# Cross-attention: score operands laid out as q high twice with k high and low, and maximum and q low with ones and k high

## The chip, the cores and the metric

The kernel runs on one core of one Trainium2 chip. The metric is the device time of one execution in microseconds (us): the median of the runs shown.

## The reference, cut to what matters

A pre-norm decoder layer on x (16, 224, 512): causal self-attention, cross-attention over a context (16, 750, 512), and a quantised gated feed-forward, each added to x. The change touches the cross-attention alone:

```
q = rmsnorm((layernorm(x) @ wq.T).reshape(B, 224, 16, 64), q_norm_w)
k = rmsnorm((ctx @ wk.T).reshape(B, 750, 4, 64), k_norm_w)
v = (ctx @ wv.T).reshape(B, 750, 4, 64)
scores = einsum("bkgqd,bksd->bkgqs", q, k)      # 4 query heads share a key head
out = softmax(scores) @ v
x = x + out @ wo.T
```

## The kernel before, in words

[...] So an operand is split into a high part, what its copy to F32R keeps, and a low part, the rest; a product of two such operands is high times high, low times high and high times low.

`cross_attention` works batch by batch (16 of them), and each batch in 8 units u of two query heads (one key head serves two units). One unit is one slot of the order of work. For a unit:

- Rough scores (`rough_scores`, L1250, four per unit: two heads by two halves of the queries, m0 to m3): two products of 512 and 238 columns give the scores of 112 queries against 750 keys in `max_bank`. DVE reduces each to a negated maximum (`maximum`, L1447). There is one such bank, so each rough product waits for the maximum before it.
- Spread (`spread_max`, L1260, "x"): a product with a unit matrix lays the four columns of maxima out as 4 rows of 448 in a bank of `piece_bank`. DVE multiplies them with a mask into rows of the score operand (`shift`, L1453), so that the score product subtracts the maximum itself.
- Scores (`scores`, L1267, s0 to s5): for 125 keys and 448 queries, two products accumulate in one of two score banks. ScalarE takes the exponential into a ring of 8 (`exponent`, L1358). The score product t waits for exponential t - 2.
- Values: PE multiplies the exponentials with v (w0 to w5); GpSimd adds the six tiles up (`add_exponentials`, L1528, a1 to a5); PE sums over partitions (z); ScalarE takes a reciprocal (n), DVE refines it and divides (`quotients`, L1462: L1464, L1465, L1467), and the result is split into high and low (l).

Operands of the score products before: `qs`, 128 rows, rows 0 to 63 q high, rows 64 to 127 q low; `k_high`, 128 rows, k high twice; together high times high and low times high in one product. The second product has 68 rows: `k_low` with k low in rows 0 to 63 and ones in rows 64 to 67, against `q_max[u % 2]`, whose rows 0 to 63 are a copy of q high for the two heads of the unit (L1456), and rows 64 to 67 the maxima (L1458). The copy stands in `shift`, ahead of the wait for the spread product.

Beside the units, each slot does pieces of preparation for this and the next batch, listed by hand in `PIECES` (L1042): kv is a projection of 125 rows of context, km and kr the statistics of keys, ks scaled keys, kt the turning of keys (3 for each half of the key heads), qt the turning of the queries of one unit, wo the output product, sv values. kt 3 to 5 stand in slot 0, kt 0 to 2 (for the next batch) in slot 6, qt in slots 1 to 7. For kt and qt, PE transposes into a bank of `piece_bank`, ScalarE copies it to the high part (`high_k` L1343, `high_q` L1352), DVE makes the low part (`low_k` L1432, `low_q` L1440), and then the bank is free for the next piece but one.

Each engine works through its own list in the order that `ORDER` (L1060) sets, and DVE in that of `DVE_ORDER` (L1062). m and x in a slot are those of the next unit:

```
ORDER = ("m0 a5 s0 l0 p0 s1 m1 w3 w4 w5 a1 p1 m2 s2 p2 s3 a2 z0 m3 n0 s4 a3 p3 s5 a4 x "
         "p4 w0 w1 w2 p5").split()
DVE_ORDER = "m0 l0 m1 p0 m2 p1 m3 p2 x n0 p3 p4 p5".split()
```

`first` prepares batch 0 with nothing beside it; `constants` (L1492) fills masks and ones.

Of the kernel before, what the change touches and what calls it, by code (L numbers as in the profile page):

```python
# [8 lines left out]
F32R = mybir.dt.float32r  # L9
I16 = mybir.dt.int16  # L10
I32 = mybir.dt.int32
ALU = mybir.AluOpType
ACT = mybir.ActivationFunctionType
# [3 lines left out]
P = 128  # L17
BATCH, SEQ, D = 16, 224, 512
TQ = SEQ // 2
NQ = SEQ // TQ  # L20
KD = D // P
CTX = 750
# [11 lines left out]
def at(b, per, n):  # L34

    return b * per + n


def wait(eng, sem, value):

    if isinstance(value, int) and value <= 0:
        return
    eng.wait_ge(sem, value)
# [28 lines left out]
def bits(ap):  # L72

    return ap.bitcast(F32)
# [646 lines left out]
XH, XD = 16, 64  # L721
KVH = 4
# [223 lines left out]
CW = 125  # L946
CT = CTX // CW
KVW = KVH * XD
KROWS = XD + 4


def cross_attention(nc, ident, ctx_t, qn, x1, wkv_t, wo_t, norm_w, x2, NB=BATCH):
# [14 lines left out]
    with semaphores(nc) as new_semaphore, ExitStack() as ctx:  # L967
        def sb(name, shape, dt=F32):
            return ctx.enter_context(nc.sbuf_tensor("b_" + name, shape, dt))
# [4 lines left out]
        def sem(name):  # L974
            return new_semaphore("b_" + name)
# [9 lines left out]
        k_weight = sb("k_weight", [P, 1])  # L985
# [4 lines left out]
        square = sb("square", [CW, KVH, XD])  # L990
        mean_sq = sb("mean_sq", [CW, CT * KVH])
        k_root, newton = sb("k_root", [CW, CT * KVH]), sb("newton", [CW, CT * KVH])
        k_high = sb("k_high", [P, KVH, CTX], F32R)
        k_low = sb("k_low", [KROWS, KVH, CTX], F32R)
        v = sb("v", [CW, CT, KVH, XD])
        ones = sb("ones", [CW, XD])
        q2 = [sb(f"q2_{i}", [TQ, NQ, 2, 2, XD]) for i in range(4)]
        qs = sb("qs", [P, XH, SEQ], F32R)
        q_max = [sb(f"q_max{i}", [KROWS, 2, SEQ], F32R) for i in range(2)]
        neg_max = sb("neg_max", [TQ, 4], F32R)  # L1000
        eye4 = sb("eye4", [TQ, 4, TQ], F32R)
        own_tile = sb("own_tile", [4, 4, TQ])
# [9 lines left out]
        max_bank = ctx.enter_context(nc.psum_tensor("b_max", [P, 1024], F32))  # L1012
        score_bank = [ctx.enter_context(nc.psum_tensor(f"b_score{i}", [P, 512], F32)) for i in range(2)]
        pv_bank = [ctx.enter_context(nc.psum_tensor(f"b_pv{i}", [P, 512], F32)) for i in range(2)]
        piece_bank = [ctx.enter_context(nc.psum_tensor(f"b_piece{i}", [P, 512], F32)) for i in range(2)]
# [11 lines left out]
        kt_done, kt_high, kt_low = sem("kt_done"), sem("kt_high"), sem("kt_low")  # L1027
        qt_done, qt_high, qt_low = sem("qt_done"), sem("qt_high"), sem("qt_low")
        rough_done, max_done = sem("rough_done"), sem("max_done")
        spread_done, shift_done = sem("spread_done"), sem("shift_done")  # L1030
        score_done, exp_done = sem("score_done"), sem("exp_done")
# [79 lines left out]
        BANK = {}  # L1111
# [88 lines left out]
        def _(pe):  # L1200
# [49 lines left out]
            def rough_scores(b, u, s):  # L1250

                h, q, j = 2 * u + s // 2, s % 2, u // 2
                pe.wait_ge(qt_low, at(b, 8, u + 1))
                pe.wait_ge(kt_high, at(b, 6, 3 * (j // 2) + 3))
                wait(pe, max_done, at(b, 32, 4 * u + s))
                for c0, c1 in ((0, 512), (512, CTX)):
                    m = pe.matmul(max_bank[0:TQ, c0:c1], qs[:, h, q * TQ:(q + 1) * TQ], k_high[:, j, c0:c1], start=True, stop=True)  # L1257
                m.then_inc(rough_done, 1)

            def spread_max(b, u, _):  # L1260
# [6 lines left out]
            def scores(b, u, t):  # L1267

                j, cols = u // 2, slice(t * CW, (t + 1) * CW)
                pe.wait_ge(shift_done, at(b, U, u + 1))  # L1270
                pe.wait_ge(kt_low, at(b, 6, 3 * (j // 2) + 3))
                wait(pe, exp_done, at(b, 48, 6 * u + t - 1))
                bank = score_bank[t % 2][0:CW, 0:2 * SEQ]
                pe.matmul(bank, k_high[:, j, cols], qs[:, 2 * u:2 * u + 2, :].rearrange("p h t -> p (h t)"), start=True, stop=False)  # L1274
                pe.matmul(bank, k_low[:, j, cols], q_max[u % 2][:, :, :].rearrange("p h t -> p (h t)"), start=False,  # L1275
                          stop=True).then_inc(score_done, 1)

            def weigh_values(b, u, t):

# [39 lines left out]
        def _(act):  # L1319
            own = Own(act, own_act)  # L1320
# [22 lines left out]
            def high_k(b, n):  # L1343
                half, c = n // 3, n % 3
                act.wait_ge(kt_done, at(b, 6, n + 1))
                if n % 3 == 0:
                    wait(act, score_done, at(b - 1, 48, 24 * half + 24))
                act.activation(k_high[:, 2 * half:2 * half + 2, 2 * c * CW:2 * (c + 1) * CW],
                               piece_bank[BANK[("kt", n)]][:, 0:4 * CW].rearrange("p (j t) -> p j t", j=2), ACT.Copy,
                               scale=k_weight[:, 0:1]).then_inc(kt_high, 1)  # L1350

            def high_q(b, n):  # L1352
                act.wait_ge(qt_done, at(b, 8, n + 1))
                wait(act, score_done, at(b - 1, 48, 6 * n + 6))
                act.activation(qs[:, 2 * n:2 * n + 2, :], piece_bank[BANK[("qt", n)]][:, 0:2 * SEQ].rearrange("p (h t) -> p h t", h=2),
                               ACT.Copy).then_inc(qt_high, 1)

            def exponent(b, u, t):  # L1358
# [46 lines left out]
        def _(dve):  # L1405
            own = Own(dve, own_dve)
# [25 lines left out]
            def low_k(b, n):  # L1432
                half, c = n // 3, n % 3
                dve.wait_ge(kt_high, at(b, 6, n + 1))
                sel = (slice(0, XD), slice(2 * half, 2 * half + 2), slice(2 * c * CW, 2 * (c + 1) * CW))
                bank = piece_bank[BANK[("kt", n)]]
                dve.scalar_tensor_tensor(k_low[sel], bank[0:XD, 0:4 * CW].rearrange("p (j t) -> p j t", j=2),
                                         k_weight[0:XD, 0:1], bits(k_high[sel]), ALU.mult, ALU.subtract).then_inc(kt_low, 1)

            def low_q(b, n):  # L1440

                dve.wait_ge(qt_high, at(b, 8, n + 1))
                low = qs[XD:P, 2 * n:2 * n + 2, :]
                dve.tensor_tensor(low, piece_bank[BANK[("qt", n)]][XD:P, 0:2 * SEQ].rearrange("p (h t) -> p h t", h=2), bits(low),
                                  ALU.subtract).then_inc(qt_low, 1)

            def maximum(b, u, s):  # L1447
                dve.wait_ge(rough_done, at(b, 32, 4 * u + s + 1))
# [3 lines left out]

            def shift(b, u, _):  # L1453

                wait(dve, score_done, at(b, 48, 6 * (u - 1)))
                dve.tensor_copy(q_max[u % 2][0:XD, :, :], bits(qs[0:XD, 2 * u:2 * u + 2, :]))  # L1456
                dve.wait_ge(spread_done, at(b, U, u + 1))
                dve.tensor_tensor(q_max[u % 2][XD:KROWS, :, :].rearrange("p h t -> p (h t)"),  # L1458
                                  piece_bank[BANK[("x", u)]][0:4, 0:2 * SEQ], own_tile[:, :, :].rearrange("p s t -> p (s t)"),
                                  ALU.mult).then_inc(shift_done, 1)  # L1460

# [30 lines left out]
            def constants():  # L1492

                dve.memset(ones[:, :], 1.0)
                dve.memset(bits(k_low[XD:KROWS, :, :]), 1.0)
                dve.tensor_copy(eye4[:, :, :], ident[0:TQ, None, 0:TQ].broadcast_to([TQ, 4, TQ]))
                dve.tensor_copy(own_tile[:, :, :], ident[0:4, 0:4, None].broadcast_to([4, 4, TQ]))
                dve.wait_ge(w_in, 64)
                own.done(dve.tensor_tensor(k_weight[:, :], weights[:, 0:1], weights[:, 1:2], ALU.mult))
# [960 lines left out]
```

## Time and profile before

| | |
|---|---|
| median of 3 runs | 3953.65 us (3951.05 to 3955.84) |
| profiled execution | 3957.29 us, span 3954.8 us |
| busy over the span | PE 3238.0, PEld 2360.8, DVE 2597.3, ACT 1834.1, POOL 1315.5 us |
| cross-attention | from about 1197 to 2970 us of the span |

PE is TensorE, PEld its weight loads, DVE VectorE, ACT ScalarE, POOL GpSimd. Times in rows are us from the start of the span, unless marked as ns. In a row of the timeline the first number is the start and the second the duration; brackets give how long the engine stood idle before it and what released it. xN merges N like instructions. A busy PE is modelled and is not PE at its peak.

### The profile page before, as it was taken

What the parts mean: (1) busy time and instruction counts of PE and PEld (TensorE: products, weight loads), DVE (VectorE), ACT (ScalarE), POOL (GpSimd) and SP (SyncE); (2) the same over time, 40 slices, a digit from 0 to 9 for tenths busy, and PEclk for the clock granted to TensorE, in tenths of its full rate; (3) what the DMA queues carried; (4) which work ended last, traced back from release to release, by engine and by line L of the source; (5) the groups of instructions that cost most, each with busy time, mean ns of one, the idle gap of its engine ahead of it and who ended that gap; (6) DMA issues with size and microseconds to landing.
All of it is one profiled execution on the core that took longest, in us unless ns stands there. A gap on an engine that the chain in (4) does not pass through costs nothing. (4 is left out here: it accounts for less than half of the span.)

```text
span 3954.8 us, 61545 instructions
## 1 busy us (share of the span) xinstructions
PE 3238.0 (82%) x17440; PEld 2360.8 (60%) x17440; DVE 2597.3 (66%) x4543; ACT 1834.1 (46%) x4273; POOL 1315.5 (33%) x1166
## 2 busy tenths in 40 slices
PE   3777778786976999999999999999992999991499
PEld 2555666564764666666666666666651788771387
DVE  5666667674664766666666776766665665777853
ACT  2545445453443444444444444444443334766763
POOL 1223223231333555555555555555550110000000
PEclk9899898897997999999999999999995999996799
DMA  1000100001333111111111111111104445778874
GB/s 57 24 15 28 28 28 14 28 24 51 112 120 82 30 40 32 43 44 36 44 41 41 40 34 44 38 32 44 39 12 191 136 157 177 256 276 325 295 258 156
DMA packets 289129, 343.48 MB, mean 87 GB/s; under 512 B 137760, under 2 KB 162336, under 8 KB 287776
## 3 DMA queue, kind: packets, MB, share of 16 engines
q1 hardware_dynamic: 284608, 320.40, 25.7%
q0 software_dynamic: 4320, 20.97, 1.4%
q14 instruction: 145, 1.19, 0.1%
q8 instruction: 56, 0.92, 0.1%
HBM read 228.04 MB, written 113.25 MB: 86 GB/s over the span
## 5 line engine op out<-in xcount | busy, mean ns | idle before, releaser
L1451 DVE TENSOR_REDUCE b_neg_max<-b_max 112x1 fp32r<-112x750 f32 x512 | 480.2, 938 | 425.8 <-PE b_max L1257 422.2
L1537 POOL TENSOR_TENSOR b_summed<-b_summed,b_expo 125x448 f32<-125x448 f32 x512 | 623.3, 1217 | 379.6 <-ACT b_expo L1364 353.1
L1364 ACT ACTIVATE b_expo<-b_score 125x448 f32<-125x448 f32 x768 | 406.0, 543 | 571.1 <-PE b_score L1275 556.7
L1257 PE MATMUL b_max<-b_k_high,b_qs 128*112 128x512 f32 (+1 forms) x1024 | 305.3, 380 | 109.2 <-DVE b_neg_max L1451 109.0
L1286 PE MATMUL b_pv<-b_expo,b_v 125*64 125x224 f32 x3072 | 358.2, 370 | 0.0
L709 POOL TENSOR_TENSOR a_prob<-a_prob,a_inv_total 112x448 f32<-112x448 f32 (+1 forms) x128 | 164.7, 1308 | 479.3 <-DVE a_inv_total L659 479.3
L1257 PEld LDWEIGHTS b_max<-b_k_high,b_qs 128*112 128x112 f32 x1024 | 149.5, 180 | 254.6 <-DVE b_neg_max L1451 153.4
L1274 PE MATMUL b_score<-b_qs,b_k_high 128*125 128x448 f32 x768 | 296.9, 387 | 0.3 <-DVE b_q_max L1458 0.2
L1275 PE MATMUL b_score<-b_q_max,b_k_low 68*125 68x448 f32 x768 | 284.3, 370 | 0.0
L1286 PEld LDWEIGHTS b_pv<-b_expo,b_v 125*64 125x64 f32 x3072 | 201.8, 139 | 117.6 <-issue 57.7
L67 PE MATMUL d_prod<-f_wd_high,f_d_ot_high 128*128 128x512 f32 x336 | 133.1, 396 | 138.5 <-DVE f_d_ot_low L2362 138.4
L543 ACT ACTIVATE a_prob<-a_prob,a_neg_max 112x112 f32<-112x112 f32 (+1 forms) x512 | 215.2, 424 | 46.4 <-DVE a_inv_total L659 44.7
L67 PE MATMUL b_piece<-b_wkv_high,b_cpair_high 128*125 128x512 f32 x384 | 155.6, 405 | 44.5 <-POOL b_cpair_low L1518 39.0
L1537 POOL TENSOR_TENSOR b_summed<-b_expo 125x448 f32<-125x448 f32 x128 | 146.5, 1144 | 120.1 <-ACT b_expo L1364 120.0
L1946 ACT ACTIVATE f_g_out<-g_prod 128x512 f32<-128x512 f32 x168 | 99.9, 595 | 176.3 <-PE g_prod L69 175.3
L67 PE MATMUL a_shared<-a_wqkv_high,a_xnt_high 128*112 128x512 f32 x384 | 176.7, 460 | 5.6 <-DVE a_kpad_low L631 2.8
L531 ACT ACTIVATE a_qt_high<-a_shared 128x224 fp32r<-128x224 f32 x64 | 22.9, 358 | 340.6 <-PE a_shared L437 340.6
L1332 ACT ACTIVATE b_kv<-b_piece 125x512 f32<-125x512 f32 x96 | 57.5, 599 | 254.6 <-PE b_piece L69 254.6
L68 PE MATMUL a_shared<-a_wqkv_high,a_xnt_low 128*112 128x512 f32 x384 | 165.9, 432 | 0.0
L1274 PEld LDWEIGHTS b_score<-b_qs,b_k_high 128*125 128x125 f32 x768 | 145.6, 190 | 31.8 <-DVE b_q_max L1458 1.7
L69 PE MATMUL a_shared<-a_wqkv_low,a_xnt_high 128*112 128x512 f32 x384 | 163.4, 426 | 0.0
L67 PEld LDWEIGHTS d_prod<-f_wd_high,f_d_ot_high 128*128 128x128 f32 x336 | 63.5, 189 | 156.6 <-DVE f_d_ot_low L2362 143.8
(301 smaller groups left out, 8654.0 us busy)
## 6 DMA issues: line engine op xcount, KB each, us to landing
b_q<-qn SPq DMA_DIRECT2D x512, 56.0 KB, 2.0
b_craw<-in_ctx_t_dram SPq DMA_DIRECT2D x96, 250.0 KB, 2.8
gate<-f_g_out SPq DMA_DIRECT2D x84, 256.0 KB, 2.0
f_g_in<-gate SPq DMA_DIRECT2D x42, 512.0 KB, 4.3
up<-f_g_out SPq DMA_DIRECT2D x84, 256.0 KB, 2.3
f_o_u<-up SPq DMA_DIRECT2D x42, 512.0 KB, 9.1
f_d_p<-gated SPq DMA_DIRECT2D x72, 256.0 KB, 4.3
f_d_u<-up SPq DMA_DIRECT2D x72, 256.0 KB, 4.6
```

The lines of the kernel that those rows point to most:

```text
L67: pe.matmul(out, sh, mh, start=start, stop=False)
L68: pe.matmul(out, sl, mh, start=False, stop=False)
L69: return pe.matmul(out, sh, ml, start=False, stop=stop)
L543: act.activation(prob[g][:, h, c], prob[g][:, h, c], ACT.Exp, bias=neg_max[:, q, h:h + 1], scale=SCALE, accum_out=total[:, q, h:h + 1]).th ...
L709: pool.tensor_tensor(pr[:, :, c0:c1], pr[:, :, c0:c1], inv_total[:, q, :, None].broadcast_to([TQ, GH, c1 - c0]), ALU.mult).then_inc(prob_d ...
L1257: m = pe.matmul(max_bank[0:TQ, c0:c1], qs[:, h, q * TQ:(q + 1) * TQ], k_high[:, j, c0:c1], start=True, stop=True)
L1274: pe.matmul(bank, k_high[:, j, cols], qs[:, 2 * u:2 * u + 2, :].rearrange("p h t -> p (h t)"), start=True, stop=False)
L1275: pe.matmul(bank, k_low[:, j, cols], q_max[u % 2][:, :, :].rearrange("p h t -> p (h t)"), start=False, stop=True).then_inc(score_done, 1)
L1286: m = pe.matmul(pv_bank[u % 2][h * XD:(h + 1) * XD, 0:SEQ], v[:, t, j, :], expo[place(u, t)][:, h * SEQ:(h + 1) * SEQ], start=t == 0, stop ...
L1364: act.activation(expo[place(u, t)][:, :], score_bank[t % 2][0:CW, 0:2 * SEQ], ACT.Exp).then_inc(exp_done, 1)
L1451: dve.tensor_reduce(neg_max[:, s:s + 1], max_bank[0:TQ, 0:CTX], AX.X, ALU.max, negate=True).then_inc(max_done, 1)
L1537: pool.tensor_tensor(summed[u % 2][:, :], first_[:, :], second[:, :], ALU.add).then_inc(summed_done, 1)
```

## The change

The first product of a pair becomes q high twice (`q_twice`) against k high over k low (`k_split`): high times high and high times low. The second has 128 rows: `k_max`, rows 0 to 3 ones, 4 to 63 zeros, 64 to 127 k high, against `q_max`, now for all 16 heads: rows 0 to 3 the maxima, 4 to 63 zeros, 64 to 127 q low. ScalarE writes k high to two places, in two activations of 64 partitions each.

```diff
--- before.py
+++ after.py
@@ -946,7 +946,6 @@
 CW = 125
 CT = CTX // CW
 KVW = KVH * XD
-KROWS = XD + 4
 
 
 def cross_attention(nc, ident, ctx_t, qn, x1, wkv_t, wo_t, norm_w, x2, NB=BATCH):
@@ -990,13 +989,13 @@
         square = sb("square", [CW, KVH, XD])
         mean_sq = sb("mean_sq", [CW, CT * KVH])
         k_root, newton = sb("k_root", [CW, CT * KVH]), sb("newton", [CW, CT * KVH])
-        k_high = sb("k_high", [P, KVH, CTX], F32R)
-        k_low = sb("k_low", [KROWS, KVH, CTX], F32R)
+        k_split = sb("k_split", [P, KVH, CTX], F32R)
+        k_max = sb("k_max", [P, KVH, CTX], F32R)
         v = sb("v", [CW, CT, KVH, XD])
         ones = sb("ones", [CW, XD])
         q2 = [sb(f"q2_{i}", [TQ, NQ, 2, 2, XD]) for i in range(4)]
-        qs = sb("qs", [P, XH, SEQ], F32R)
-        q_max = [sb(f"q_max{i}", [KROWS, 2, SEQ], F32R) for i in range(2)]
+        q_twice = sb("q_twice", [P, XH, SEQ], F32R)
+        q_max = sb("q_max", [P, XH, SEQ], F32R)
         neg_max = sb("neg_max", [TQ, 4], F32R)
         eye4 = sb("eye4", [TQ, 4, TQ], F32R)
         own_tile = sb("own_tile", [4, 4, TQ])
@@ -1251,10 +1250,10 @@
 
                 h, q, j = 2 * u + s // 2, s % 2, u // 2
                 pe.wait_ge(qt_low, at(b, 8, u + 1))
-                pe.wait_ge(kt_high, at(b, 6, 3 * (j // 2) + 3))
+                pe.wait_ge(kt_low, at(b, 6, 3 * (j // 2) + 3))
                 wait(pe, max_done, at(b, 32, 4 * u + s))
                 for c0, c1 in ((0, 512), (512, CTX)):
-                    m = pe.matmul(max_bank[0:TQ, c0:c1], qs[:, h, q * TQ:(q + 1) * TQ], k_high[:, j, c0:c1], start=True, stop=True)
+                    m = pe.matmul(max_bank[0:TQ, c0:c1], q_twice[:, h, q * TQ:(q + 1) * TQ], k_split[:, j, c0:c1], start=True, stop=True)
                 m.then_inc(rough_done, 1)
 
             def spread_max(b, u, _):
@@ -1271,9 +1270,10 @@
                 pe.wait_ge(kt_low, at(b, 6, 3 * (j // 2) + 3))
                 wait(pe, exp_done, at(b, 48, 6 * u + t - 1))
                 bank = score_bank[t % 2][0:CW, 0:2 * SEQ]
-                pe.matmul(bank, k_high[:, j, cols], qs[:, 2 * u:2 * u + 2, :].rearrange("p h t -> p (h t)"), start=True, stop=False)
-                pe.matmul(bank, k_low[:, j, cols], q_max[u % 2][:, :, :].rearrange("p h t -> p (h t)"), start=False,
-                          stop=True).then_inc(score_done, 1)
+                for i, (keys, queries) in enumerate(((k_split, q_twice), (k_max, q_max))):
+                    m = pe.matmul(bank, keys[:, j, cols], queries[:, 2 * u:2 * u + 2, :].rearrange("p h t -> p (h t)"),
+                                  start=i == 0, stop=i == 1)
+                m.then_inc(score_done, 1)
 
             def weigh_values(b, u, t):
 
@@ -1345,14 +1345,17 @@
                 act.wait_ge(kt_done, at(b, 6, n + 1))
                 if n % 3 == 0:
                     wait(act, score_done, at(b - 1, 48, 24 * half + 24))
-                act.activation(k_high[:, 2 * half:2 * half + 2, 2 * c * CW:2 * (c + 1) * CW],
-                               piece_bank[BANK[("kt", n)]][:, 0:4 * CW].rearrange("p (j t) -> p j t", j=2), ACT.Copy,
-                               scale=k_weight[:, 0:1]).then_inc(kt_high, 1)
+                for i, keys in enumerate((k_split, k_max)):
+                    r = slice(i * XD, (i + 1) * XD)
+                    m = act.activation(keys[r, 2 * half:2 * half + 2, 2 * c * CW:2 * (c + 1) * CW],
+                                       piece_bank[BANK[("kt", n)]][r, 0:4 * CW].rearrange("p (j t) -> p j t", j=2), ACT.Copy,
+                                       scale=k_weight[r, 0:1])
+                m.then_inc(kt_high, 1)
 
             def high_q(b, n):
                 act.wait_ge(qt_done, at(b, 8, n + 1))
                 wait(act, score_done, at(b - 1, 48, 6 * n + 6))
-                act.activation(qs[:, 2 * n:2 * n + 2, :], piece_bank[BANK[("qt", n)]][:, 0:2 * SEQ].rearrange("p (h t) -> p h t", h=2),
+                act.activation(q_twice[:, 2 * n:2 * n + 2, :], piece_bank[BANK[("qt", n)]][:, 0:2 * SEQ].rearrange("p (h t) -> p h t", h=2),
                                ACT.Copy).then_inc(qt_high, 1)
 
             def exponent(b, u, t):
@@ -1432,17 +1435,17 @@
             def low_k(b, n):
                 half, c = n // 3, n % 3
                 dve.wait_ge(kt_high, at(b, 6, n + 1))
-                sel = (slice(0, XD), slice(2 * half, 2 * half + 2), slice(2 * c * CW, 2 * (c + 1) * CW))
+                sel = (slice(XD, P), slice(2 * half, 2 * half + 2), slice(2 * c * CW, 2 * (c + 1) * CW))
                 bank = piece_bank[BANK[("kt", n)]]
-                dve.scalar_tensor_tensor(k_low[sel], bank[0:XD, 0:4 * CW].rearrange("p (j t) -> p j t", j=2),
-                                         k_weight[0:XD, 0:1], bits(k_high[sel]), ALU.mult, ALU.subtract).then_inc(kt_low, 1)
+                dve.scalar_tensor_tensor(k_split[sel], bank[XD:P, 0:4 * CW].rearrange("p (j t) -> p j t", j=2),
+                                         k_weight[XD:P, 0:1], bits(k_max[sel]), ALU.mult, ALU.subtract).then_inc(kt_low, 1)
 
             def low_q(b, n):
 
                 dve.wait_ge(qt_high, at(b, 8, n + 1))
-                low = qs[XD:P, 2 * n:2 * n + 2, :]
-                dve.tensor_tensor(low, piece_bank[BANK[("qt", n)]][XD:P, 0:2 * SEQ].rearrange("p (h t) -> p h t", h=2), bits(low),
-                                  ALU.subtract).then_inc(qt_low, 1)
+                sel = (slice(XD, P), slice(2 * n, 2 * n + 2))
+                dve.tensor_tensor(q_max[sel], piece_bank[BANK[("qt", n)]][XD:P, 0:2 * SEQ].rearrange("p (h t) -> p h t", h=2),
+                                  bits(q_twice[sel]), ALU.subtract).then_inc(qt_low, 1)
 
             def maximum(b, u, s):
                 dve.wait_ge(rough_done, at(b, 32, 4 * u + s + 1))
@@ -1452,10 +1455,8 @@
 
             def shift(b, u, _):
 
-                wait(dve, score_done, at(b, 48, 6 * (u - 1)))
-                dve.tensor_copy(q_max[u % 2][0:XD, :, :], bits(qs[0:XD, 2 * u:2 * u + 2, :]))
                 dve.wait_ge(spread_done, at(b, U, u + 1))
-                dve.tensor_tensor(q_max[u % 2][XD:KROWS, :, :].rearrange("p h t -> p (h t)"),
+                dve.tensor_tensor(q_max[0:4, 2 * u:2 * u + 2, :].rearrange("p h t -> p (h t)"),
                                   piece_bank[BANK[("x", u)]][0:4, 0:2 * SEQ], own_tile[:, :, :].rearrange("p s t -> p (s t)"),
                                   ALU.mult).then_inc(shift_done, 1)
 
@@ -1492,7 +1493,9 @@
             def constants():
 
                 dve.memset(ones[:, :], 1.0)
-                dve.memset(bits(k_low[XD:KROWS, :, :]), 1.0)
+                dve.memset(bits(q_max[0:XD, :, :]), 0.0)
+                own.done(dve.memset(bits(k_max[0:XD, :, :]), 0.0))
+                dve.memset(bits(k_max[0:4, :, :]), 1.0)
                 dve.tensor_copy(eye4[:, :, :], ident[0:TQ, None, 0:TQ].broadcast_to([TQ, 4, TQ]))
                 dve.tensor_copy(own_tile[:, :, :], ident[0:4, 0:4, None].broadcast_to([4, 4, TQ]))
                 dve.wait_ge(w_in, 64)
```

## Rows read from the trace of the kernel before

**Rows 1.** Windows: busy PE, PEld, DVE, ACT, POOL; granted clock, DMA share, GB/s.

```profile
1254.00:2968.00 1714.00, 1566.63 (x8924) 1055.69 (x8925) 1172.36 (x1786) 737.66 (x1602) 925.85 (x816) 0.98 0.15 38
```

**Rows 2.** Who waited for whom, 1250 to 2970 us: us in total, times, longest.

```profile
PE b_max L1257 <- DVE b_neg_max L1451: 107.3, 84, 2.4
...
DVE b_q_max L1458 <- PE b_piece L1264: 76.5, 46, 2.0
```

**Rows 3.** Groups by shape, same stretch: count, busy, mean ns, idle before.

```profile
L1456 DVE CAST b_q_max<-b_qs 64x448 fp32r<-64x448 f32 x128 | 105.4, 823 | 0.5
...
L1348 ACT ACTIVATE b_k_high<-b_piece,b_k_weight 128x500 fp32r<-128x500 f32 x93 | 62.7, 674 | 80.6 <-PE b_piece L1226 80.5
```

**Rows 4.** Score products by tile, ns as min/median/max, first and last start.

```profile
L1274 PE MATMUL b_score<-b_qs,b_k_high x768: 361/368/735, 1254.9 to 2967.2; 128*125 128x448 f32 x192
...
L1275 PE MATMUL b_score<-b_q_max,b_k_low x768: 361/368/575, 1255.5 to 2967.4; 68*125 68x448 f32 x192
```

**Rows 5.** Timeline, end of slot 4 into slot 5: start, us, instruction, idle before.

```profile
1971.62 0.37 PE L1264 MATMUL b_piece<-b_eye,b_neg_max 112*4 112x448 f32 x1 [0.22 <-DVE b_neg_max L1451]
...
1971.81 0.38 DVE L1456 CAST b_q_max<-b_qs 64x448 fp32r<-64x448 f32 x1
...
1971.95 4.91 POOL L1537 TENSOR_TENSOR b_summed<-b_summed,b_expo 125x448 f32<-125x448 f32 x4
...
1973.27 1.38 DVE L1465 SCALAR_TENSOR_TENSOR b_excess<-b_excess,b_recip 128x224 f32<-128x224 f32 x1
...
1977.37 0.60 PE L1257 MATMUL b_max<-b_k_high,b_qs 128*112 128x512 f32 x2 [2.36 <-DVE b_neg_max L1451]
```

**Rows 6.** Timeline, end of slot 5 into slot 6.

```profile
1985.66 2.38 POOL L1537 TENSOR_TENSOR b_summed<-b_summed,b_expo 125x448 f32<-125x448 f32 x2 [0.41 <-ACT b_expo L1364]
1985.92 1.12 DVE L1456 CAST b_q_max<-b_qs 64x448 fp32r<-64x448 f32 x1
...
1988.12 0.39 DVE L1465 SCALAR_TENSOR_TENSOR b_excess<-b_excess,b_recip 128x224 f32<-128x224 f32 x1
...
1991.83 0.59 PE L1257 MATMUL b_max<-b_k_high,b_qs 128*112 128x512 f32 x2 [2.10 <-DVE b_neg_max L1451]
```

**Rows 7.** Timeline, end of slot 6 into slot 7.

```profile
1997.44 4.83 POOL L1537 TENSOR_TENSOR b_summed<-b_summed,b_expo 125x448 f32<-125x448 f32 x4 [5.32 <-ACT b_expo L1364]
...
2000.05 1.22 DVE L1456 CAST b_q_max<-b_qs 64x448 fp32r<-64x448 f32 x1
...
2000.88 0.54 ACT L1355 ACTIVATE b_qs<-b_piece 128x448 fp32r<-128x448 f32 x1
...
2003.20 0.63 DVE L1444 TENSOR_TENSOR b_qs<-b_piece,b_qs 64x448 fp32r<-64x448 f32 x1
...
2004.85 0.59 PE L1257 MATMUL b_max<-b_k_high,b_qs 128*112 128x512 f32 x2 [0.98 <-DVE b_neg_max L1451]
```

**Rows 8.** Timeline, end of slot 7 into slot 0.

```profile
2012.77 1.07 DVE L1456 CAST b_q_max<-b_qs 64x448 fp32r<-64x448 f32 x1
...
2012.99 0.37 PE L1264 MATMUL b_piece<-b_eye,b_neg_max 112*4 112x448 f32 x1
...
2016.46 0.65 PE L1226 MATMUL b_piece<-ident,b_kn 125*128 125x125 f32 x4 [0.87 <-DVE b_qs L1444]
```

**Rows 9.** Timeline, slot 0, keys of the second half being turned.

```profile
2021.27 0.67 ACT L1348 ACTIVATE b_k_high<-b_piece,b_k_weight 128x500 fp32r<-128x500 f32 x1
...
2021.83 0.55 ACT L1364 ACTIVATE b_expo<-b_score 125x448 f32<-125x448 f32 x1
...
2022.78 0.37 PE L1274 MATMUL b_score<-b_qs,b_k_high 128*125 128x448 f32 x1
...
2023.64 0.36 PE L1264 MATMUL b_piece<-b_eye,b_neg_max 112*4 112x448 f32 x1 [0.28 <-DVE b_neg_max L1451]
```

**Rows 10.** Timeline, start of cross-attention on DVE.

```profile
1197.55 2.56 DVE L1495 MEMSET b_k_low<- 4x3000 f32 x1 [0.66 <-issue]
...
1210.28 0.42 DVE L1412 TENSOR_REDUCE b_mean_sq<-b_square 125x4 f32<-125x256 f32 x1 [9.26 <-POOL b_square L1524]
```

## The prediction

> **What bounds the kernel now.** I read the page first (busy time, slices, last chain), then windows of the span, then the waits of the one stretch that the change touches, then its groups by shape, and last the timeline of one batch. The last chain lies in the feed-forward and says nothing of cross-attention, which runs from 1197 to 2970 us and is joined to the rest only by its length: what it gains or loses, the whole kernel does. In its body PE is busy 1566.6 of 1714 us at a granted clock of 0.98, and DVE 1172 and ACT 738 [rows 1]. So PE sets the pace, and only the 147 us in which it stands still can be won. The waits name most of that: PE waits 107.3 us in 84 places for the DVE maximum before a rough product [rows 2]. The timeline shows that this is nearly always the second rough product of a slot, m1, because DVE reaches the maximum of m0 late: it still has shift, quotients and the low half of a piece of the slot before in its queue. One batch shows m1 waits of 2.36, 2.10 and 0.98 us in slots 5, 6 and 7 [rows 5 to 7], 5.44 us of about 6.7 per batch (107.3 / 16). In slot 0 the same lateness shows as 0.87 us ahead of the key transposes [rows 8].
>
> **The copy.** It is 128 instructions of 0.823 us mean, 105.4 us of DVE [rows 3]. That is not the gain: it counts only where the copy delays the shift, and the shift's lateness ends in a PE wait. In 46 of 128 units the shift waits for the spread product instead, 76.5 us in all [rows 2]; there the copy fills a hole and its removal is worth nothing. These are the ends of slots 1 to 3, about three per batch. At the end of slot 0 DVE is free again before m0, so nothing is won there either. Four slot ends are left, 4 to 7.
>
> The copy's duration shows something more. It takes 0.38 us alone, but 1.12 or 1.22 us when a GpSimd addition runs at its start [rows 5 to 7]. L1465, the second quotient step with both inputs in SBUF, does the same: 0.39 us free [rows 6], 1.38 us when it starts 0.09 us after an addition began (four of them in 4.91 us, so 1.23 each; the second begins at 1973.18) [rows 5]. In both cases DVE finishes some 0.24 us after that addition's end. So an instruction moved earlier can run into an addition that the copy had waited out for it.
> The Trainium skill, SBUF — State Buffer, Who interferes with whom, puts it so: whichever of the two engines issues first keeps the shared port for its whole instruction and the other is held. The trace agrees (0.39 against 1.38 us); with this rule ignored, the gains below would be about twice as large.
>
> Per slot end, in us of PE wait taken away, with both ends:
> - Slot 4: the spread product ends at 1971.99, the copy at 1972.19, so the shift moves up by some 0.16 [rows 5]. L1465 then starts at 1973.11 instead of 1973.27, and the second addition, no longer pushed by the copy, at 1973.05 to 1973.18. If DVE is first, 0.99 more is won; if not, only the 0.16. I take 0.5; ends 0.1 and 1.15.
> - Slot 5: the copy goes whole, 1.1. L1465 moves from 1988.12 to 1987.02, inside the second addition (1986.85 to 1988.04) [rows 6], and ends at 1988.28 instead of 1988.51: 0.23. Ends 0.2 and 1.1.
> - Slot 6: the copy goes whole, 1.2. L1465 would land at 2001.15, just behind the start of the fourth addition (2001.06) [rows 7], which alone would leave 0.23. But the additions themselves come later here, because ACT does (below), so it likely runs free; then the next bound is q's high part on ACT, ended at 2001.42 before and some 1.07 later after, against a low half that started at 2003.20: at most 0.7. I take 0.6; ends 0 and 0.98 (the wait that is there).
> - Slot 7: the spread product is through at 2013.40, the copy ended at 2013.84: 0.44, of which the same addition effect leaves some 0.25 [rows 8]. Ends 0 and 0.44.
> Sum 1.58 per batch, times 16 is 25; the last batch turns no new keys and its last slot ends lack a successor, so 24 us.
>
> **Two activations for a key piece.** ACT's copy of 128x500 takes 0.674 us, 96 times [rows 3]. It becomes two of 64x500. I price the second like the first: the trace has no half-height one, and the time of these follows the elements per partition in every row I have; ends 0 and 0.67 each. ACT has room (738 of 1714 us), but order matters: the second halves push the exponentials of slots 6 and 0. In slot 0 the piece before pushes the third exponential and with it the last piece from 2021.27 to 2021.82; it then ends at 2023.16, and the fourth exponential at 2023.70 instead of 2022.38, while the last score product, which needs its bank, started at 2022.78 [rows 9]. So PE waits 0.9 there. Most of this had been a wait anyway: the spread product behind it stood until 2023.64 for DVE [rows 9], and now goes at about 2024.15 (0.5 late); and the next piece behind it needs the bank of the keys just turned, so it waits for DVE's low half in any case. I take 0.2 lost per batch in slot 0 (ends 0 and 0.96), and 0.1 in slot 6, where the same pattern runs up against an even later DVE. That is 5 us. In the first pass, where the three pieces of keys follow each other with nothing beside them, the extra 0.67 counts: 1.5 us (0 to 2). DVE's low half now waits for the second activation; that is in the same terms.
>
> **What costs nothing.** The second score product sees 128 rows instead of 68: the product with 128 rows and the one with 68 both have a median of 368 ns and a minimum of 361 [rows 4], so nothing; ends 0 and 0. Memsets grow from one of 3000 columns (2.56 us) by one of 3000 and one of 3584, 5.6 us and a handshake, on DVE at the start, where DVE next idles 9.26 us [rows 10]; the cover exceeds the cost by over 3 us. The rough product waits for the keys' low part instead of their high part, but the low part is made at the end of slot 6 at the latest for the first half of the heads, before m0 of slot 7 that first uses it, and for the second half three slots before use. Low halves of q and k, and the shift, keep shape and count; they only write elsewhere. The wait for the scores of two units back leaves DVE and was always met. DMAs are untouched.
>
> **Sum.** 24 - 5 - 1.5 = 17.5, say 18. The profiled execution took 3957.29 us (3.6 above the median of 3953.65), so it would be 3939, and the median 3936.
>
> **Rivals.**
> - The whole cut comes through: GpSimd's additions, moved a little themselves, never catch L1465. Then 1.15 + 1.1 + 0.7 + 0.44 = 3.4 per batch, 54 us, less 6.5: 3906. For it: the order of starts differs by 0.1 us or less in slots 4, 6. Against: slot 5 lies 0.17 inside. Something between is likelier than all. Chance 0.22 for 3922 and less.
> - DVE stays pinned to the ends of the additions: every slot end gives only 0.1 to 0.25, 0.7 per batch, 11 us, and the ACT terms take 6 or more of it: 3948, no change. For it: the arithmetic of slot 5. Chance 0.20; in it is the case that the change doesn't do what it says, since a copy that is not there cannot come back in the trace but could turn out to have been no delay anywhere.
> - Slower: ACT's second halves decide. If the last score product's 0.96 us are lost whole in slots 6 and 0 of each batch, 31 times, because the spread product and the shift behind it move as well and DVE's next chain starts later, that is 30 us against a gain of some 15: 3969. It decides from about 0.8 us lost per such slot. The term that I took is 0.1 to 0.2 since PE would have stood there for DVE. Chance 0.11.
> - The forecast, 3922 to 3945: 0.47.
>
> **Numbers.** 0.2% is 8 us, about what a measurement of this kernel can tell from no change. Faster by more: 0.47 + 0.22 = 0.69. Within: 0.20. Slower by more: 0.11. The range leaves out the upper part of the slower case and the very best: 3908 to 3957.
>
> **What would show it.** The group of the DVE copy is gone, that of the ACT copy of keys is 192 of 64x500 at about 0.67 us each. PE's wait for the maximum at L1257 falls from 107 to about 85 us; slot 6's m1 wait from 2.10 to about 1.9, slot 7's from 0.98 to about 0.4. The count of L1465 over 1 us rises in slot 5. New waits of PE for an exponential appear ahead of the last score product in slots 6 and 0. Both score products stay at 368 ns. I am wrong if the half-height activation costs far from 0.67 us, if the score products with the new operands slow down, if L1465 is seldom held after all, or if the maximum wait falls and the time doesn't.

## The result and the profile after

The changed kernel takes 3914.16 us (median of 4 runs, 3911.19 to 3920.13) against 3952.4 us (4 runs): ratio 0.9906, 95% interval 0.9891 to 0.992, 38 us less. The forecast had the sign and 18 us. Its profiled execution has a span of 3913.2 us, 41.6 less than before. The body of cross-attention, from the first spread product to the last, before and after (columns as in [rows 1]):

```profile
1253.69:2958.59 1704.90, 1557.53 (x8868) 1049.88 (x8868) 1168.65 (x1779) 733.93 (x1593) 920.37 (x811) 0.98 0.15 38
1252.71:2918.13 1665.42, 1539.10 (x8868) 1037.27 (x8868) 1097.78 (x1651) 801.99 (x1686) 929.83 (x811) 0.99 0.16 39
```

The body is 39.5 us shorter. PE does the same 8868 products in 18 us less of busy time, and stands still 21 us less. The waits (us in total, times, longest) of the kernel before that [rows 2] do not show:

```profile
PE b_piece L1264 <- DVE b_neg_max L1451: 17.4, 67, 1.0
PE b_piece L1226 <- DVE b_qs L1444: 14.3, 15, 1.9
```

and those of the kernel after, 1250 to 2930 us, to be held against these and [rows 2]:

```profile
DVE b_q_max L1459 <- PE b_piece L1263: 137.3, 94, 2.6
...
PE b_max L1256 <- DVE b_neg_max L1454: 75.2, 80, 1.9
PE b_score L1274 <- ACT b_expo L1367: 29.7, 30, 1.2
PE b_piece L1263 <- DVE b_neg_max L1454: 9.7, 37, 1.0
PE b_piece L1225 <- DVE b_q_max L1447: 9.5, 15, 0.7
```

PE's wait for the maximum before a rough product fell by 32 us, to 75, and a new wait for exponentials of 30 us came: these two about cancel. What is won by waits, 22 us in all (150 to 128), lies in the smaller ones, for the last maximum before the spread product, and for DVE's low halves. The shift now waits for the spread product in 94 units instead of 46. The groups by shape:

```profile
L1466 DVE SCALAR_TENSOR_TENSOR b_excess<-b_excess,b_recip 128x224 f32<-128x224 f32 x127 | 109.5, 862 | 4.3
...
L1350 ACT ACTIVATE b_k_max<-b_piece,b_k_weight 64x500 fp32r<-64x500 f32 x93 | 62.7, 674 | 1.2
L1350 ACT ACTIVATE b_k_split<-b_piece,b_k_weight 64x500 fp32r<-64x500 f32 x93 | 62.5, 672 | 49.0 <-PE b_piece L1225 45.6 <-issue 1.6
```

A half-height activation costs the whole 0.67 us. L1466, the second quotient step (L1465 before), grew from 674 to 862 ns mean: it now runs into additions more often. The score products, by tile, did not move from [rows 4]:

```profile
L1274 PE MATMUL b_score<-b_q_twice,b_k_split x768: 360/368/737, 1254.0 to 2926.8; 128*125 128x448 f32 x192
L1274 PE MATMUL b_score<-b_q_max,b_k_max x768: 358/367/575, 1254.5 to 2927.0; 128*125 128x448 f32 x192
```

Where the time went shows in the length of each slot, taken from the spread product that opens it to the next one and summed over the 16 batches: slot 5 from 231.9 to 202.4 us, slot 6 from 208.7 to 210.8, slot 7 from 201.5 to 187.5 (15 batches), slot 0 from 169.8 to 181.7, slot 1 from 265.0 to 256.3, the others within 1. Slot 5 alone has three quarters of the net gain. Its start in a batch of the kernel after, to be read beside [rows 5]:

```profile
1951.95 4.84 POOL L1540 TENSOR_TENSOR b_summed<-b_summed,b_expo 125x448 f32<-125x448 f32 x4
1952.02 0.61 DVE L1459 TENSOR_TENSOR b_q_max<-b_piece,b_own_tile 4x448 fp32r<-4x448 f32 x1
...
1952.56 0.37 DVE L1465 TENSOR_TENSOR b_excess<-b_pv,b_recip 128x224 f32<-128x224 f32 x1
...
1952.97 0.39 DVE L1466 SCALAR_TENSOR_TENSOR b_excess<-b_excess,b_recip 128x224 f32<-128x224 f32 x1
...
1956.08 0.59 PE L1256 MATMUL b_max<-b_k_split,b_q_twice 128*112 128x512 f32 x2 [1.07 <-DVE b_neg_max L1454]
```

The second of the merged additions, taken by itself, in the kernel before and after:

```profile
1973.26 1.15 POOL L1537 TENSOR_TENSOR b_summed<-b_summed,b_expo 125x448 f32<-125x448 f32 x1
...
1953.17 1.19 POOL L1540 TENSOR_TENSOR b_summed<-b_summed,b_expo 125x448 f32<-125x448 f32 x1
```

Before, L1465 started at 1973.27, 0.01 us behind the addition, and took 1.38 us; in 14 of 16 batches it was held like this. Now L1466 starts 0.20 us ahead of it and takes 0.39 us. It is ahead of the second addition in all 16 batches; in the last batch the first addition still holds it, at 0.77 us. The wait before m1 is 1.07 us, not 2.36. Over the 16 batches these waits fell from 35.2 to 16.9 us, by 18, but the slot lost 29.5. The rest is TensorE's clock. Windows from spread to spread, slots 5 and 6; before:

```profile
1971.62:1985.53 13.91, 11.26 (x65) 7.50 (x66) 11.71 (x21) 5.12 (x14) 10.06 (x8) 1.00 0.07 17
1985.53:1999.54 14.01, 11.54 (x65) 7.50 (x65) 10.77 (x17) 6.14 (x14) 5.45 (x5) 0.88 0.19 53
```

and in a batch of the kernel after in which it still falls:

```profile
1951.61:1964.33 12.72, 11.37 (x65) 7.48 (x66) 10.94 (x20) 5.13 (x14) 10.38 (x8) 1.00 0.08 18
1964.33:1978.89 14.56, 11.64 (x66) 7.29 (x66) 11.30 (x16) 7.86 (x15) 4.99 (x5) 0.88 0.20 51
```

A granted clock of 0.88 over 14.01 us is 3.4 us at the lower level (1.2 instead of 2.4 GHz). It comes right behind the m1 wait: in this slot 6 of the kernel before, the 12 value products behind the wait take 2.04 us instead of 1.36. All windows of slots 5 and 6 together hold 54 us at the lower level before, in 14 of the 16 batches, now in slot 5 and now in slot 6 (which is why slot 5 took 13.9 us in some batches and 15.5 in others). After, it is 20 us, in 6 batches, all in slot 6. A slot with one such spell is 0.8 to 1.6 us longer than the same slot without; summed over both slots, that is 25 us before and 7 after.

### The profile page after: what moved, and what is told of

Read it like the earlier page. It is cut to its first block and busy times, and to the rows that moved or that the text cites. A ratio compares the mean times of both kernels' runs of the same rounds, so it can differ in the third digit from the quotient of the medians.

```text
span 3913.2 us, 61403 instructions
## 1 busy us (share of the span) xinstructions
PE 3215.9 (82%) x17440; PEld 2345.2 (60%) x17440; DVE 2532.0 (65%) x4417; ACT 1904.4 (49%) x4369; POOL 1327.9 (34%) x1166
## 5 line engine op out<-in xcount | busy, mean ns | idle before, releaser
L1540 POOL TENSOR_TENSOR b_summed<-b_summed,b_expo 125x448 f32<-125x448 f32 x512 | 631.7, 1234 | 352.6 <-ACT b_expo L1367 328.4
L1256 PE MATMUL b_max<-b_k_split,b_q_twice 128*112 128x512 f32 (+1 forms) x1024 | 300.6, 375 | 78.2 <-DVE b_neg_max L1454 78.1
L1274 PE MATMUL b_score<-b_q_twice,b_k_split 128*125 128x448 f32 x768 | 297.4, 387 | 29.9 <-ACT b_expo L1367 29.7
L1274 PE MATMUL b_score<-b_q_max,b_k_max 128*125 128x448 f32 x768 | 282.3, 368 | 0.0
L1256 PEld LDWEIGHTS b_max<-b_k_split,b_q_twice 128*112 128x112 f32 x1024 | 147.4, 177 | 221.8 <-DVE b_neg_max L1454 127.1
L67 PE MATMUL b_piece<-b_wkv_high,b_cpair_high 128*125 128x512 f32 x384 | 154.5, 402 | 41.6 <-POOL b_cpair_low L1521 39.2
L1274 PEld LDWEIGHTS b_score<-b_q_twice,b_k_split 128*125 128x125 f32 x768 | 143.6, 187 | 70.8 <-ACT b_expo L1367 37.5
L1459 DVE TENSOR_TENSOR b_q_max<-b_piece,b_own_tile 4x448 fp32r<-4x448 f32 x128 | 78.3, 612 | 139.4 <-PE b_piece L1263 137.3
```

Source lines behind the costliest of these rows:

```text
L67: pe.matmul(out, sh, mh, start=start, stop=False)
L1256: m = pe.matmul(max_bank[0:TQ, c0:c1], q_twice[:, h, q * TQ:(q + 1) * TQ], k_split[:, j, c0:c1], start=True, stop=True)
L1274: m = pe.matmul(bank, keys[:, j, cols], queries[:, 2 * u:2 * u + 2, :].rearrange("p h t -> p (h t)"), start=i == 0, stop=i == 1)
L1540: pool.tensor_tensor(summed[u % 2][:, :], first_[:, :], second[:, :], ALU.add).then_inc(summed_done, 1)
```

## The experiments

**Copy alone and activations alone.** The first leaves out the copy and fills its rows with zeros, so the scores lack k low times q high; the second is the kernel of before with two activations per key piece.

```diff
-                dve.tensor_copy(q_max[u % 2][0:XD, :, :], bits(qs[0:XD, 2 * u:2 * u + 2, :]))
```

> The kernel of before without the copy of q high; rows 0 to 63 of that operand hold zeros, so the term k low times q high is left out of the scores. Everything else, the 68 rows and the one activation per key piece too, is as before. Theory 1 (the copy's removal gives all of the gain, part of it through TensorE's clock, and the second activation costs some 10 us): 3952 - 38 - 10 = about 3904, with the low-clock spells in slots 5 and 6 down from about one per batch to at most half of that. Theory 2 (waits only, as the prediction summed them: 24 us): 3928.

Measured 3904.73 us, ratio 0.9877 (0.9862 to 0.9892), 50 us less.

```diff
+                for i in range(2):
+                    r = slice(i * XD, (i + 1) * XD)
+                    m = act.activation(k_high[r, ...], piece_bank[BANK[("kt", n)]][r, ...], ACT.Copy, scale=k_weight[r, 0:1])
```

> The kernel of before with each copy of a key piece made by two activations of 64 partitions. Theory 1: two of 0.67 us each, new waits of PE for an exponential ahead of the last score product in slots 0 and 6, +6 to +14 us, the clock as before. Theory 2 (ACT has room, hidden): within 2 us of before.

Measured 3977.25 us, ratio 1.0067 (1.0053 to 1.0081): 22 us more, above what I expected. Its exponential wait is 26.5 us in 31 places, and slot 7 too now has 20 us at the lower clock level, where the kernel before had none.

**The copy put back.** A copy of the same shape at the old place of the changed kernel:

```diff
+                dve.tensor_copy(spare[u % 2][0:XD, :, :], bits(q_twice[0:XD, 2 * u:2 * u + 2, :]))
                 dve.wait_ge(spread_done, at(b, U, u + 1))
```

> The changed kernel with a copy of q high (64x448) made by DVE into a tile that nothing reads, at the place where the old copy stood. Theory 1: all of the gain goes and the activations' price shows, 3955 to 3965, with one low-clock spell per batch again. Theory 2 (the gain comes from the new layout or from elsewhere): it stays near 3914 to 3930.

Measured 3918.39 us, ratio 0.991 (0.9897 to 0.9924): 4 us above the changed kernel, which is within the noise, and theory 1 has fallen. The copy is all there, 0.873 us mean, and still the second quotient step (L1468 here) runs free. Timeline at the end of slot 4:

```profile
1952.25 0.38 DVE L1459 CAST b_spare<-b_q_twice 64x448 fp32r<-64x448 f32 x1
1952.40 4.91 POOL L1542 TENSOR_TENSOR b_summed<-b_summed,b_expo 125x448 f32<-125x448 f32 x4
1952.55 0.60 DVE L1461 TENSOR_TENSOR b_q_max<-b_piece,b_own_tile 4x448 fp32r<-4x448 f32 x1
1953.08 0.37 DVE L1467 TENSOR_TENSOR b_excess<-b_pv,b_recip 128x224 f32<-128x224 f32 x1
1953.49 0.39 DVE L1468 SCALAR_TENSOR_TENSOR b_excess<-b_excess,b_recip 128x224 f32<-128x224 f32 x1
```

From copy to the second quotient step are 1.24 us; in [rows 5] they are 1.46. The shift starts before the copy's end and the quotients before the shift's; in the kernel before, neither does:

```profile
1972.20 0.62 DVE L1458 TENSOR_TENSOR b_q_max<-b_piece,b_own_tile 4x448 fp32r<-4x448 f32 x1
1972.85 0.39 DVE L1464 TENSOR_TENSOR b_excess<-b_pv,b_recip 128x224 f32<-128x224 f32 x1
```

What differs is the shift's output: rows 0 to 3 instead of 64 to 67. That is theory 3, and the next three runs are its test.

**The place of the shift.** First, in the kernel of before, its output goes to rows 0 to 3 of a tile nobody reads, with a constant as maxima, so the true maximum isn't subtracted. The others are the changed kernel with rows 32 to 35, with that useless copy and without it.

```diff
-                dve.tensor_tensor(q_max[0:4, 2 * u:2 * u + 2, :]...
+                dve.tensor_tensor(q_max[32:36, 2 * u:2 * u + 2, :]...
-                dve.memset(bits(k_max[0:4, :, :]), 1.0)
+                dve.memset(bits(k_max[32:36, :, :]), 1.0)
```

> The kernel of before, copy of q high included, with the shift writing into rows 0 to 3 of a tile that nothing reads instead of rows 64 to 67 of the score operand, whose maxima rows hold a constant -16 (so the subtraction of the true maximum is left out). Theory 3 (new, from the run with the copy put back: the shift's place decides. In rows 64 to 67 it starts 0.1 us later behind the copy, and the quotients 0.1 us later behind it, than in rows 0 to 3, and in slot 4 these 0.2 us let the GpSimd addition in ahead of L1465): some 3900 to 3925, L1465 at 0.39 us in slot 4. Theory 1 (the copy is what costs): within 5 us of before.

> The changed kernel with the useless copy of q high and with maxima and ones in rows 32 to 35 instead of 0 to 3. Theory 3: copy and place together bring everything back that the change won, and the activations' price stays: 3965 to 3985, L1465 at 1.38 us in slot 4. Theory 1, or any theory in which the place is nothing: 3918, as with the copy alone.

> The changed kernel with maxima and ones in rows 32 to 35 instead of 0 to 3, without a copy. Theory 3 (either the missing copy or the place is enough to be ahead of the addition in slot 4): 3914 to 3935, L1465 at 0.39 us in slot 4. A theory in which only the place counts: 3965 or more.

Measured 3905.39 (ratio 0.9877), 3963.91 (1.0024) and 3917.15 us (0.9908). The first has the copy, and is as fast as the run without the copy (3904.73). The new place of the shift alone, or the missing copy alone, brings the whole gain; only the copy and rows 32 or 64 together take it away. The run with both is 10 us slower than the kernel before, 1 us less than I had expected and 12 less than two activations cost in the kernel before; that difference stays open. Its timeline, same spot, with the second addition taken by itself:

```profile
1970.12 0.38 DVE L1459 CAST b_spare<-b_q_twice 64x448 fp32r<-64x448 f32 x1
1970.28 4.89 POOL L1542 TENSOR_TENSOR b_summed<-b_summed,b_expo 125x448 f32<-125x448 f32 x4
1970.51 0.61 DVE L1461 TENSOR_TENSOR b_q_max<-b_piece,b_own_tile 4x448 fp32r<-4x448 f32 x1
1971.16 0.39 DVE L1467 TENSOR_TENSOR b_excess<-b_pv,b_recip 128x224 f32<-128x224 f32 x1
1971.57 1.14 POOL L1542 TENSOR_TENSOR b_summed<-b_summed,b_expo 125x448 f32<-125x448 f32 x1
1971.58 1.38 DVE L1468 SCALAR_TENSOR_TENSOR b_excess<-b_excess,b_recip 128x224 f32<-128x224 f32 x1
```

It takes 0.39 us from copy to shift instead of 0.30, and 0.65 from shift to quotients instead of 0.53. The step starts 0.01 us behind the second addition and is held, as in 12 of the 16 batches; in the run with copy and rows 0 to 3 it starts 0.21 ahead of it.

**One slot.** The copy is left out for unit 5 only (`if u != 5`), 16 of 128:

> The kernel of before without the copy of q high for unit 5 alone, the one made at the end of slot 4 (16 of 128; the operand keeps an older unit's q high, so the low part of the scores of unit 5 is wrong there). Theory 3 with the clock: this one place, 0.1 us of order between L1465 and an addition, gives about 1.2 us of wait per batch and most of the low clock, 30 us or more of the 50 that all 128 give: 3905 to 3930. If the gain is spread over the slots: 3945 or more.

Measured 3925.61 us, ratio 0.9927 (0.9914 to 0.9941): 29 of the 50 us from one eighth of the copies, and slot 5 takes 204.0 us instead of 231.9. The shift still writes rows 64 to 67 here, and yet the second quotient step is ahead of the second addition, by 0.06 us:

```profile
1962.27 0.39 DVE L1466 SCALAR_TENSOR_TENSOR b_excess<-b_excess,b_recip 128x224 f32<-128x224 f32 x1
...
1962.34 1.33 POOL L1538 TENSOR_TENSOR b_summed<-b_summed,b_expo 125x448 f32<-125x448 f32 x1
```

**Without the additions.** GpSimd adds 32 columns of 448 and the rest of the sums is left out, in the kernel before and in the one after:

```diff
-                pool.tensor_tensor(summed[u % 2][:, :], first_[:, :], second[:, :], ALU.add)...
+                pool.tensor_tensor(summed[u % 2][:, 0:32], first_[:, 0:32], second[:, 0:32], ALU.add)...
```

> The kernel of before with GpSimd adding up 32 of the 448 columns of the exponentials; the sums of the other columns are left out (a constant stands there). Theory 3 (DVE's copy and L1465 are held by additions that run when they start): copy 0.38 us and L1465 0.39 us everywhere, and the time at or below that of the changed kernel: 3885 to 3915. If they are slow for another reason than GpSimd's reads: durations and time as before.

> The changed kernel with the same short additions. Theory 3: with nothing to be held by, copy and place are worth only their own 0.4 to 0.6 us at the slot ends where the shift is late, 4 per batch, some 25 us, against 20 us or so that two activations cost (3977 - 3955): within 12 us of the short-addition run of before. If the gain of the change does not hang on the additions: about 40 us below that run.

Measured 3874.59 and 3874.52 us (0.9798 and 0.9801), the first 10 us below the range I gave, and the second within the 12 us of it that I gave: with additions too short to hold DVE for long, the change is worth nothing. The copy in the first, by tile:

```profile
L1456 DVE CAST b_q_max<-b_qs x128: 374/375/387, 1253.9 to 2880.2; 64x448 fp32r<-64x448 f32 x128
```

The second quotient step is not short everywhere, as I had expected: in slots 2 and 3 it still takes 1.06 to 1.08 us in 15 of 16 batches, beside GpSimd's other work (`cpair_low`, 1.25 us). By the lengths of the slots, the change loses 18 us in slot 0 and 4 in slot 6 there, and wins 8, 5 and 9 in slots 1, 5 and 7: the copy's delay and the additional activations cancel.

**The clock.** Products of 64 columns that nobody reads keep TensorE at work in the m1 wait. The first run has 20 in slot 5 and 20 in slot 6; the second, whose edit is shown, has 35 and 31; the third is the changed kernel with 26 in slot 6:

```diff
+                if s == 1 and u in (6, 7):
+                    for _ in range(35 if u == 6 else 31):
+                        pe.matmul(pv_bank[u % 2][0:XD, 448:512], eye4[:, 0, 0:XD], eye4[:, 0, 0:XD], start=False, stop=False)
                 wait(pe, max_done, at(b, 32, 4 * u + s))
```

> The kernel of before with 20 products of 64 columns and no use issued on TensorE ahead of the second rough product in slots 5 and 6, where PE stands for 2.1 to 2.4 us. They move no other engine's work. Theory 1 (that standing drops the clock for some 3.4 us a batch afterwards, which costs about 1.6 us each time): the granted clock is 1.00 in slots 5 and 6 and the time falls by 15 to 25 us. Theory 2 (the low clock lies beside waits and costs nothing): no change, or some us slower where the products outlast the wait.

With 20 of them the wait in slot 5 was half filled: 3945.69 us (median of 11 runs, 3936.95 to 3950.2), ratio 0.9977 (0.9968 to 0.9986), with 20 us of low clock left in slot 5 and none in slot 6. That is 9 us less, between no change and the 15 to 25 of my theory, so the price stayed open, and the next two runs were to settle it.

> The kernel of before with useless products of 64 columns ahead of the second rough product, 35 in slot 5 and 31 in slot 6, at 0.062 us each (measured with 20) some 2.2 and 1.9 us, so that TensorE hardly stands there. Theory: no low clock in slots 5 and 6, and 54 us of low clock before at 0.47 us lost per us is 25 us: 3925 to 3940. If low clock costs nothing: 3950 or more.

> The changed kernel with 26 such products in slot 6 alone, where the last low clock of its body follows a wait of 1.8 us. Theory: 20 us of low clock gone, 5 to 10 us less: 3904 to 3911. If it costs nothing: 3914 to 3918.

Measured 3932.63 us (0.9942, 0.9929 to 0.9956) and 3905.71 us (0.9878). Slots 5 and 6 of the first, by windows:

```profile
1962.18:1976.09 13.91, 13.27 (x100) 9.70 (x101) 11.72 (x21) 5.12 (x14) 10.06 (x8) 1.00 0.07 17
1976.09:1988.53 12.44, 11.75 (x97) 8.45 (x97) 10.78 (x17) 6.15 (x14) 5.47 (x5) 1.00 0.22 60
```

Slot 6 takes 12.44 us instead of 14.01 with its chain on DVE unchanged, and no window of slots 5 and 6 shows the lower clock any more. So low clock behind these waits cost 22 us before and 8.5 after. The difference, 13.5 us, is rough, as each of the two costs is known to some 6 us; the lengths of the slots with and without a spell gave 25 and 7, so 18, which is also by how much PE's busy time for the same products fell. Some 13 to 18 of the 38 us are the clock's.

**Better versions.** The changed kernel with the second activation behind the next exponential (and a semaphore of its own), then with the second rough product behind the three value products on TensorE, in some slots:

```diff
+                part(1, k_max, kt_high)
+                pending.append(lambda: part(0, k_split, kt_split))
...
+            LATE = "m0 a5 s0 l0 p0 s1 w3 w4 w5 m1 a1 p1 ...".split()
+                walk(b, u, front, back, do, LATE if u in (3, 5, 6, 7) else ORDER)
```

> The changed kernel with the two activations of a key piece taken apart: the one that DVE waits for first, the other behind the next exponential. Theory 1 and 3 (two activations in a row hold up the exponentials that the last score product of slots 0 and 6 needs, 30 us of waits in the trace): those waits fall to less than half, 3895 to 3907. If ACT's sum of work is the cost: 3914.

> The last kernel with the second activation deferred, and on TensorE in slots 5 and 6 the second rough product behind the three value products that used to follow it (1.36 us of work) instead of ahead of them. Theory (TensorE waits there for a maximum that comes at its own time, 1.06 and 1.6 us a batch, and the last low-clock spells follow these waits): both waits nearly gone, no low clock in the body, 3899 less some 35: 3860 to 3872. Rival (DVE is what paces these slots, so the wait only moves behind the value products to the next maximum): 3885 to 3899.

> As the kernel before it, in slots 3, 5, 6 and 7. Slots 3 and 7 have waits of 0.86 and 0.7 us, shorter than the 1.36 us of the value products, so DVE gets its second rough product some 0.5 us later there. Theory: another 5 to 20 us less than with slots 5 and 6 alone. Rival (the later maximum comes back as a wait at the spread product): no less, or more.

> The deferred kernel with the second rough product behind the value products in slots 3 and 7 alone. From the two runs before: moving it in slots 5 and 6 gave 2 us, in 3 and 7 another 32. Expected 3866 to 3873; if slots 5 and 6 are needed as well, 3880 or more.

Deferred: 3898.72 us (0.9862), 15 us less than the change alone, with an exponential wait of 14.2 us instead of 29.7 and 7 us of low clock in slot 6 instead of 20. Late in slots 5 and 6 as well: 3897.15 us (0.9853), the rival's case and no clear change: most of the wait moves to m2, and only the last low clock goes. Late in 3, 5, 6 and 7: 3865.58 us (0.9777, 0.9764 to 0.979), the best of all, 88 us below the kernel before, and 32 below the run before it where I had expected 5 to 20. In 3 and 7 alone: 3882.66 us (0.982), worse than the 3866 to 3873 expected; slot 6 has 24 us of low clock there, and is 14 us longer than in the run with all four.

## Why the prediction was half right

Its mechanism, that what the copy saves comes through or not by the order in which DVE and the additions start, was right. Its sum was not:

- The term of slot 4 failed. I took 0.5 us a batch, between 0.1 and 1.15, because I left open which of L1465 and the second addition would be first. The m1 waits of slot 5 fell by 1.14 a batch, 18 us in all instead of 8. The open order came from a wrong reading: I divided the row of four additions evenly and put the second at 1973.18, with L1465 0.09 us behind it. It begins at 1973.26, and L1465 is 0.01 us behind. Take away the copy and L1465 is first in all 16 batches, by 0.06 us in most, as the run without the copy of unit 5 shows.
- The clock was no term at all, because I read a granted clock of 0.98 for the whole body and stopped there. It was 13 to 18 us.
- That the shift and the low halves "only write elsewhere" at no price was also wrong for the shift, but did not move the result. Its old place costs DVE 0.2 us in a unit: the shift starts 0.09 us later behind the copy than with rows 0 to 3, and the quotients start 0.03 us behind the shift's end where they now overlap with it by 0.07. The new place is enough for the gain by itself (3905.39 us, with the copy still made), but with the copy gone it isn't needed: with rows 32 to 35 the changed kernel takes 3917.15 us against 3914.16, within the noise.
The Trainium skill, VectorE: DVE Perf Modes, Two Vector instructions with no wait between them, says that an instruction whose operand starts in another group of 32 partitions than the last one in that memory is held until all earlier ones have finished. The trace agrees, 0.09 to 0.12 us at each such change.
- Slots 5 and 7: 0.23 and 0.25 taken, 0.28 and 0.32 measured by their waits. So of 1.12 us of copy at the end of slot 5 only a quarter came through, since L1466 is now held there in 15 of 16 batches, at 1.37 us: the stall moved to the next instruction, as forecast. Slot 6: 0.6 taken, 0.5 measured by the m1 wait, 0.9 by the slot's length.
- The activations were mis-sized: 6.5 us taken, 22 measured in the kernel of before, 15 won back by deferring one, and 12 between the change and the run without the copy. PE's wait for an exponential is 1.1 us in slot 0, near the 0.9 worked out, but little of it was covered by waits that had been there anyway: slot 0 grew by 0.74 us a batch in all, and slot 1 gave 0.54 of that back. Slot 6, priced at 0.1, has 0.8 us of it.
- The parts do not close exactly. With the sizes measured, they sum to between 26 and 47 us; 38 were measured. The forecast left gains out in two terms and a cost in the third, so its errors partly cancelled, by luck.
- That the 128 rows of the second product cost nothing was right by its duration, 367 ns against 368. No run has that change or the memsets by itself.

## What to carry to other kernels

A chain on VectorE that runs beside GpSimd additions moves in jumps of an addition, so an edit worth 0.1 us can be worth 1 (slot 4), and of one worth 1.1 us a quarter may be left (slot 5): look at which instruction starts next to which addition, in rows of single instructions and not in merged ones. Price each wait of TensorE by the granted clock of the windows behind it, slot by slot, not by the mean over the stage. Undo a change by parts before believing its reason: this one saves a copy, and its result came as well with the copy in place.

## What was not expected of the hardware

With waits of TensorE of 2.4 and 2.1 us in slots 5 and 6, some 3.4 us at the lower clock followed in one slot or the other in 14 of 16 batches; with waits of 1.1 and 1.8 us, in 6. A VectorE instruction whose output rows begin at 64 or 32 between neighbours at 0 costs 0.1 us on either side. An activation of 64 partitions costs what one of 128 does, 0.67 us.
